# Loads issued ahead of three layer boundaries, a shortened GpSimd preamble, and two VectorE and TensorE details in a four-layer kernel

**Profiler page.** One profiled execution on the slowest core, in us unless ns is written; L12 is line 12 of the kernel. 1 busy time (PEld: TensorE's weight loads), 2 busy tenths in 40 slices (PEclk: granted clock), 3 DMA queues, 4 the chain that ended last, 5 costly groups with the idle time before them and its releaser, 6 DMA issues. The chain is left out here.

```text
span 2948.6 us, 38134 instructions
## 1 busy us (share of the span) xinstructions
PE 2660.3 (90%) x13672; PEld 1729.5 (59%) x13672; DVE 1635.5 (55%) x2390; ACT 989.1 (34%) x1823; POOL 1120.4 (38%) x879
## 2 busy tenths in 40 slices
PE   6979999999698699999999999877989989996887
PEld 4556666666355475666656666545656656664454
DVE  2768887877641433434434334214787878877512
ACT  3224333341222433525435344212323333332222
POOL 2866776677320000000000000005876757766200
PEclk9999999999899799999999999989999999998999
DMA  5556544545425100010000000043555545445124
GB/s 178 178 155 164 138 122 125 140 128 127 120 64 184 67 15 24 8 32 17 15 26 6 31 17 8 8 177 99 146 140 133 139 130 130 122 127 157 58 93 164
DMA packets 136971, 288.33 MB, mean 98 GB/s; under 512 B 11056, under 2 KB 54192, under 8 KB 135760
## 3 DMA queue, kind: packets, MB, share of 16 engines
q1 hardware_dynamic: 136784, 285.84, 33.5%
HBM read 241.79 MB, written 44.02 MB: 97 GB/s over the span
## 5 line engine op out<-in xcount | busy, mean ns | idle before, releaser
L1159 DVE TENSOR_TENSOR_SCAN r_ring<-V,r_ring 128x512 f32<-128x512 f32 x512 | 593.7, 1205 | 167.3 <-ACT V L917 159.5
L991 POOL TENSOR_TENSOR r_ring<-r_ring,r_kT 128x1020 f32<-128x1020 f32 x256 | 604.2, 2360 | 0.0
L1005 POOL TENSOR_TENSOR r_ring<-r_ring,r_rT 128x1024 f32<-128x1024 f32 x96 | 226.5, 2359 | 171.8 <-DVE r_ring L1159 171.8
L1637 POOL TENSOR_TENSOR l_xnew<-l_xtok,l_b 128x512 f32<-128x512 f32 x16 | 19.9, 1267 | 707.2 <-DMA x_after<-l_xnew 663.1
L980 POOL TENSOR_TENSOR r_m<-r_m,r_ext 128x1024 f32<-128x1024 f32 x80 | 173.9, 2175 | 203.4 <-DVE r_m L1139 203.4
L1346 PE MATMUL D<-l_xnT,l_w 128*128 128x256 f32 x1024 | 239.1, 388 | 13.2 <-DVE l_hidden L1693 7.2
L1424 PE MATMUL D<-l_w,l_hidden 128*128 128x512 f32 x512 | 232.1, 598 | 0.8 <-DVE l_hidden L1693 0.8
L1346 PEld LDWEIGHTS D<-l_xnT,l_w 128*128 128x128 f32 x1024 | 192.0, 192 | 65.3 <-issue 25.3
L1562 ACT ACTIVATE l_probs<-l_probs,l_small 128x512 f32<-128x512 f32 x256 | 182.4, 713 | 120.9 <-DVE l_small L1670 118.7
L754 PE MATMUL O<-r_ring,red 128*32 128x256 f32 x2048 | 163.2, 395 | 61.1 <-POOL r_ring L1005 24.6
L1164 DVE TENSOR_TENSOR r_ring<-r_ring,O 128x1024 f32<-128x1024 f32 x160 | 195.3, 1221 | 5.5
(11 more groups left out here) (218 smaller groups left out, 4701.6 us busy)
## 6 DMA issues: line engine op xcount, KB each, us to landing
r_ring<-v_rows SPq DMA_DIRECT2D x256, 512.0 KB
x_after<-r_xr SPq DMA_DIRECT2D x16, 512.0 KB, 6.9
l_w<-in_l_w SPq DMA_DIRECT2D x2, 4096.0 KB, 25.9
v_rows<-r_vb SPq DMA_DIRECT2D x256, 31.9 KB
r_xin<-in_x SPq DMA_DIRECT2D x8, 512.0 KB, 8.8
r_gc<-in_ctxT SPq DMA_DIRECT2D x8, 512.0 KB, 8.9
r_xr<-in_x SPq DMA_DIRECT2D x8, 512.0 KB, 8.0
l_xtok<-x_after SPq DMA_DIRECT2D x8, 512.0 KB, 3.8
```

What stands on the lines that cost most here:

```text
L991: pool.tensor_tensor(kv[:, :, 1:T], kv[:, :, 1:T], kT[parity][:, c:c + 1, 0:T - 1].broadcast_to([P, 4, T - 1]), ALU.mult).then_inc(s["kv"], 1)
L1005: pool.tensor_tensor(ring[g % RING][:, :, :], ring[g % RING][:, :, :], rT[st.parity][:, g // 4:g // 4 + 1, :].broadcast_to([P, 4, T]), ALU ...
L1159: dve.tensor_tensor_scan(half, wrep[:, :], half, 0.0, ALU.mult, ALU.add)\
```

**Old kernel.**

| what | value |
|---|---|
| time, median of 3 runs | 2956.77 us (2955.93 to 2960.7) |
| profiled execution: its own time, its span | 2950.46 us, 2948.6 us |
| mean granted TensorE clock | 0.967 of full |
| busy share: PE, PEld, DVE, ACT, POOL | 90%, 59%, 55%, 34%, 38% |
| first load of x (layer 0) issued at | 7.24 us |
| first TensorE matmul at | 16.82 us |
| one mix: DVE multiply (L1139), POOL add (L980) | 1220 ns, 2175 ns |

**Reference program.**

```python
def _L0_xattn_ref(x, state, ...):            # B 8, L 256, E 512, H 32 heads of S 16; _L2_xattn_ref is the same with its own weights
    xa = _ln(x, ln1_w, ln1_b)
    sx = concatenate([state[:, 1:2] - xa[:, :1], xa[:, :-1] - xa[:, 1:]], axis=1)
    xxx = tanh((xa + sx * maa_x) @ maa_w1).reshape(b, l, 5, DM)
    xxx = einsum('blfd,fde->blfe', xxx, maa_w2)
    xm = xa[:, :, None] + sx[:, :, None] * (maa_stack + xxx)      # five mixes: k, w, v, r, g
    w = exp(-exp(time_decay + tanh(xw @ td_w1) @ td_w2))
    r, k, v, g = xr @ Wr.T, xk @ Wk.T, xv @ Wv.T, silu(xg @ Wg.T)
    def step(s, rkvw):
        a = k_t[..., :, None] * v_t[..., None, :]
        out = einsum('bhi,bhij->bhj', r_t, u * a + s)
        return (a + w_t[..., :, None] * s, out)
    out = scan(step, s0, rkvw)                                    # over L
    x1 = x + (group_norm(out) * gn_w + gn_b) * g @ Wo.T
    xc = _ln(x1, ln2_w, ln2_b); sx2 = token shift of xc
    rr = sigmoid((xc + sx2 * ffn_maa_r) @ Wfr.T); kk = square(relu((xc + sx2 * ffn_maa_k) @ Wfk.T))
    return x1 + rr * (kk @ Wfv.T)
def _L1_xattn_ref(x, latents, ...):          # x is the context, latents the output of layer 0
    h = concatenate([x, latents], axis=1)
    q, kv = latents @ q_w + q_b, h @ kv_w + kv_b                  # 16 heads of 32
    attn_out = softmax(masked(q @ k.T / DH)) @ v @ out_w + out_b + latents
    return gelu(rmsnorm(attn_out) @ mlp_w1 + mlp_b1) @ mlp_w2 + mlp_b2 + latents
def _L3_xattn_ref(h_english, h_lojban, ...):
    q, k, v = h_english @ w_q.T, h_lojban @ w_k.T, h_lojban @ w_v.T
    context = softmax(q @ k.T / sqrt(h)) @ v
    return h_english + alpha * context @ w_o.T
x = _L0(x, ctx); x = _L1(ctx, x); x = _L2(x, ctx); return _L3(x, ctx)
```

**Modification.** Tiles that two layers use in turn (`pairs`, `wk`, `c`, `sx`, `xin0`, `l_par`, `front`) are now allocated once, outside the layers. On that ground SyncE issues the next layer's first loads inside the block of the layer before: x, parameters and most of the first weights for the recurrent layers (for layer 0 in the block of the constants), x and the `wk` and `wq` weights for the latent layer, and all inputs of three batches for the cross layer, whose other five batches have buffers of their own and are loaded at its start. The last guests' weights and contexts are loaded in step 6 as their tiles come free, no longer at the head of step 7. GpSimd clears its tiles behind the first norm's inverse root, and TensorE no longer waits for that. In step -1 VectorE does the add of each mix too. In the cross layer a product into a half of a PSUM buffer waits for the reading of that half alone.

```diff
+def load_first_x(sp, k, s, w, x_src):
+    sp.dma_start(as_tokens(k["xin0"]), x_src.rearrange("b (s p) e -> b p s e", p=P)[0]).then_inc(s["x_loaded"], 16)
+    sp.dma_start(front_views(k)[3], w["par"]).then_inc(s["weights"], 16)
+def load_first_weights(sp, k, s, w):
+    w1, td1, w2, _ = front_views(k)
+    sp.dma_start(w1[:, :, :], w["w1"].rearrange("(c p) n -> p c n", p=P)).then_inc(s["weights"], 16)
+    for i, dst in enumerate(v_rows_views(k)):
+        sp.dma_start(dst, w["WvT"].rearrange("(o p) n -> p o n", p=P)[:, 2 * i:2 * i + 2, :]).then_inc(s["weights_v"], 16)
+    sp.dma_start(w2[:, :, :], w["w2"]).then_inc(s["weights_a"], 16)
+    sp.dma_start(as_weights(k["wk"]), w["Wk"].rearrange("(c p) n -> p c n", p=P)).then_inc(s["weights_a"], 16)
+    sp.dma_start(td1[:, :, :], w["td1"].rearrange("(c p) n -> p c n", p=P)).then_inc(s["weights_a"], 16)
...
+def load_latent_first(sp, k, s, w, x_src):
+    sp.wait_ge(s["x_stored"], 16)
+    sp.dma_start(as_tokens(k["sx"]), x_src.rearrange("b (s p) e -> b p s e", p=P)[0]).then_inc(s["l_x"], 16)
+    sp.dma_start(as_weights(k["pairs"][0]), w["wk"].rearrange("(c p) n -> p c n", p=P)).then_inc(s["l_weights"], 16)
+    sp.dma_start(k["l_par"][:, :], w["par"]).then_inc(s["l_weights"], 16)
+    sp.dma_start(as_weights(k["pairs"][1]), w["wq"].rearrange("(c p) n -> p c n", p=P)).then_inc(s["l_weights_q"], 16)
...
+def cross_first(k):
+    parts = [k["sx"][:, :]] + ring_parts(k)
+    return [[as_tokens(parts[3 * i]), as_state(parts[3 * i + 1]), as_tokens(parts[3 * i + 2])] for i in range(3)]
+def load_cross(sp, s, n, buffers, x_src, keys, values):
+    xtok, kT, v = buffers
+    sp.wait_ge(s["x_stored"], 16 * B + 16 * (n + 1))
+    sp.dma_start(xtok, x_src.rearrange("b (s p) e -> b p s e", p=P)[n]).then_inc(s[f"x_in{n}"], 16)
+    wait_pieces(sp, s, 1, n)
+    sp.dma_start(kT, keys[n]).then_inc(s[f"x_in{n}"], 16)
+    sp.dma_start(v, values[n]).then_inc(s[f"x_in{n}"], 16)
...
+                def load_last_guests(st, g):
+                    n = st.n(-1)
+                    if g == 1:
+                        wait_apart(sp, s, s["k"], up_to(n, 1, 1))
+                        sp.dma_start(wk[:, :, :], guest["keys_w"]).then_inc(s["guest_w"], 16)
+                        wait_apart(sp, s, s["tanh_d"], up_to(st.n(0), 4, 4))
+                        load_context("xin0", [p.batch for p in pieces_here if p.home == "xin0"][0])
+                    elif g == 7:
+                        wait_apart(sp, s, s["v"], up_to(n, 1, 1))
+                        sp.dma_start(wv[:, :, :], guest["values_w"]).then_inc(s["guest_w"], 16)
+                    elif g == 10:
+                        wait_apart(sp, s, s["tanh_d"], up_to(n, 4, 4))
+                        load_context("xin1", [p.batch for p in pieces_here if p.home == "xin1"][0])
...
-                    if st.first_t == B - 1:
-                        n = st.n(0)
-                        wait_apart(sp, s, s["k"], up_to(n, 1, 1))
-                        wait_apart(sp, s, s["v"], up_to(n, 1, 1))
-                        wait_apart(sp, s, s["tanh_d"], up_to(n, 4, 4))
-                        load_guest_weights(wk, wv)
-                        for home in ("xin0", "xin1"):
-                            load_context(home, [p.batch for p in pieces_here if p.home == home][0])
...
+                        if st.first_t == B - 2:
+                            load_last_guests(st, g)
...
+                    if st.first_t == B:
+                        wait_apart(sp, s, s["shift_mixed"], up_to(st.n(1), 5, 5))
+                        wait_apart(sp, s, s["reduced"], up_to(st.n(1), NG, NG))
+                        load_next(sp)
...
-                pe.wait_ge(s["zeros"], up_to(layer, 5, 5))
...
-                pool.memset(decay[0][:, :, 0:1], 0.0).then_inc(s["zeros"], 1)
-                pool.memset(decay[1][:, :, 0:1], 0.0).then_inc(s["zeros"], 1)
-                pool.memset(th[:, :, :], 0.0).then_inc(s["zeros"], 1)
-                pool.wait_ge(s["zeros"], up_to(layer, 5, 3))
-                for half in range(2):
-                    row = DD * half + DM
-                    pool.memset(th[row:row + 1, 0:5, :], 1.0).then_inc(s["zeros"], 1)
-                pool.wait_ge(s["zeros"], up_to(layer, 5, 5))
...
+                        if st.first_t == -2:
+                            clear()
+                    elif j in TURN and st.ahead and st.wkv:
...
-                        dve.tensor_tensor(cm(mixed_in(st, turn)), dc, cm(sx), ALU.mult).then_inc(s["shift_mixed"], 1)
+                        m = cm(mixed_in(st, turn))
+                        dve.tensor_tensor(m, dc, cm(sx), ALU.mult).then_inc(s["shift_mixed"], 1)
+                        if st.first_t == -1:
+                            dve.wait_ge(s["shift_mixed"], up_to(n, 5, turn + 1))
+                            dve.tensor_tensor(m, m, ext[:, :, 1:T + 1], ALU.add).then_inc(s["mixed"], 1)
...
-                sp.wait_ge(s["x_stored"], 16)
-                sp.dma_start(xtok[0][:, :, :], xs[0]).then_inc(s["l_x"], 16)
-                load(wk, "wk", "l_weights")
-                sp.dma_start(par[:, :], w["par"]).then_inc(s["l_weights"], 16)
-                load(wq, "wq", "l_weights_q")
...
+                    if st.last:
+                        wait_apart(sp, s, s["l_nt_made"], up_to(n - 1, 1, 1))
+                        wait_apart(sp, s, s["l_stored"], 16)
+                        load_next(sp)
...
-                def load(n):
-                    i = n % DEEP
-                    sp.wait_ge(s["x_stored"], 16 * B + 16 * (n + 1))
-                    sp.dma_start(xtok[i][:, :, :], xs[n]).then_inc(s[f"x_x{i}"], 16)
-                    wait_pieces(sp, s, 1, n)
-                    sp.dma_start(kT[i][:, :, :], keys[n]).then_inc(s[f"x_kv{i}"], 16)
-                    sp.dma_start(v[i][:, :, :], values[n]).then_inc(s[f"x_kv{i}"], 16)
                 sp.dma_start(alpha[:, :], w["alpha"].partition_broadcast(P)).then_inc(s["x_weights"], 16)
-                for n in range(DEEP):
-                    load(n)
+                for n in range(len(ahead), B):
+                    load_cross(sp, s, n, (xtok[n][:, :, :], kT[n][:, :, :], v[n][:, :, :]), x_src, keys, values)
...
-                    if n + DEEP < B:
-                        load(n + DEEP)
...
-                    pe.wait_ge(s[f"x_x{i}"], 16 * (n // DEEP + 1))
+                    i = n
+                    pe.wait_ge(s[f"x_in{i}"], 48)
...
-                    if n >= 1:
-                        pe.wait_ge(s["x_y"], TT * n)
                     for tt in range(TT):
+                        if n >= 1:
+                            pe.wait_ge(s["x_y"], TT * (n - 1) + tt + 1)
...
+                load_first_x(sp, k, s, rw(0), t["x"])
                 for dst, name in ((k["ident"], "c_ident"), (k["red"], "c_red"), (k["centre"], "c_centre"),
                                   (k["same"], "c_same"), (k["mean"], "c_mean"),
                                   (k["keys_bias"], "l_keys_bias"),
                                   (k["stT"], "state_rows"), (k["s0"], "state_heads")):
                     sp.dma_start(dst[tuple([slice(None)] * len(dst.shape))], t[name]).then_inc(s["constants"], 16)
+                load_first_weights(sp, k, s, rw(0))
...
+        def latent_next(sp):
+            load_latent_first(sp, k, s, latent, scratch[0])
+        def recurrent_next(sp):
+            load_first_x(sp, k, s, rw(1), scratch[1])
+            load_first_weights(sp, k, s, rw(1))
+        def cross_next(sp):
+            for n, buffers in enumerate(cross_first(k)):
+                load_cross(sp, s, n, buffers, scratch[2], keys, values)
```

More of the change, by code:

```diff
@@ L277, in pipeline, with as_weights, as_state, as_tokens @@
         body(Step(layer, t))
-def rwkv_layer(nc, layer, k, sems, w, x_src, x_dst, v_rows, guest=None, products=None):
+def as_weights(x):
+    return x[:, 0:NC * E].rearrange("p (c n) -> p c n", n=E)
+def as_state(x):
+    return x.rearrange("p (j t) -> p j t", t=T)
+def as_tokens(x):
+    return x[:, :].rearrange("p (s e) -> p s e", e=E)
+def ring_parts(k):
+    return [k["pairs"][i // 2][:, 1024 * (i % 2):1024 * (i % 2) + 1024] for i in range(RING)]
+def front_views(k):
+    x, sizes = k["front"], (NC * 5 * DM, NC * DD, 6 * E // 2, NPAR * NC)
+    at = [sum(sizes[:i]) for i in range(len(sizes) + 1)]
+    parts = [x[:, at[i]:at[i + 1]] for i in range(len(sizes))]
+    return [p.rearrange("p (a b) -> p a b", a=a) for p, a in zip(parts, (NC, NC, 6, NPAR))]
@@ new lines, in v_rows_views @@
+def v_rows_views(k):
+    return [k["c"][:, 1024 * i:1024 * i + 1024].rearrange("p (o n) -> p o n", n=E) for i in range(2)]
+def load_first_x(sp, k, s, w, x_src):
[9 more added lines that the diff above has]
+    sp.dma_start(td1[:, :, :], w["td1"].rearrange("(c p) n -> p c n", p=P)).then_inc(s["weights_a"], 16)
@@ L282, in rwkv_layer @@
+def rwkv_layer(nc, layer, k, sems, w, x_src, x_dst, v_rows, load_next, guest=None, products=None):
```

(84 more changed lines are left out.)

**Forecast.** The prediction took TensorE, busy for 90% of the span, to bound the kernel and summed its waits taken away: 56.5 us, from 2957 to about 2901 us, range 2882 to 2924.

**Outcome.** Faster: a run takes 2.4% less time than it did.

| | before | after |
|---|---|---|
| time, median of 3 runs | 2956.77 us | 2884.35 us (2882.53 to 2891.79) |
| profiled execution: its own time, its span | 2950.46, 2948.6 us | 2882.53, 2880.7 us |
| mean granted TensorE clock | 0.967 | 0.976 |
| busy us of PE | 2660.3 | 2653.2 |

The ratio is 0.9758 (95% interval 0.9728 to 0.9788): 72.4 us less between the medians, 67.9 us between the two profiled spans. TensorE does the same matmuls; it is busy for 7.1 us less, and for the rest it waits less. The line of PE in 40 slices is at 9 in 26 slices before (the 35 above is a miscount) and in 30 after.

What follows compares the result with a forecast made beforehand.

Steps and rivals of the forecast that it cites:

- the guests' loads: Layers 0 and 2, last guests' loads moved from step 7's head into step 6: 23 of 28.6 us counted as gained.
- The cross layer: TensorE's 21.3 us of waits for x there: five later waits go, the first shrinks; 19 us with the clock's recovery.
- The latent layer's start: TensorE's wait at the start of the latent layer: 4 of 5.9 us counted as gained.
- The first norms: Starts of layers 0 and 2, costing 27.8 us: only the load leaves that path, giving 2 and 5.5 us.
- VectorE's adds: Recurrent layers, adds taken from GpSimd: 1.22 us for 2.175 per add, some 3 us over both layers.
- The slowing that was named as the way to a longer time: Recurrent layers: loads moved into steps 6 and 8 delay the scan's row loads; near 2970 us, chance of slower 0.02.

**Why the time fell by more than the sum of the prediction.**

**The main cause** is that TensorE no longer waits for loads: of 55.8 us (16.9 and 11.7 for the guests' loads, 21.3 and 5.9 for x) 5.0 are left, as waits for the end of a block. The largest part of the gain is the move of the last guests' loads from the head of step 7 into step 6. The kernel before with that move alone took 2922.89 us against 2958.74 us of the kernel before beside it: 35.9 us by the medians, of 74.3 for the whole change, and 32 (26 to 38) by the ratio.

The direction and the places were foreseen, and the price of the cross layer nearly; the time of 2884.35 us lies in the range of 2882 to 2924, near its lower end and 17 us under the forecast of 2901. That it lies in the range at all is partly luck: in the two profiled executions the terms gave some 76 us at their places in place of the 56.5 counted, and 8.6 us were lost again, for which the sum had no term.

**The term that was mis-sized: the guests' loads, counted as 23 of the 28.6 us that TensorE waited for them; step 7 became 33.9 us shorter over both layers.** The reason given was that VectorE works on during the wait, so that part of it comes back later, against which the clock recovers. VectorE did work on, but over both layers nothing came back by it. In window tables of the kernel before (us, busy time of PE, PEld, DVE, ACT, POOL, granted clock, DMA share, GB/s), each of the two waits, the first guest product behind it, and the stretch in which VectorE then stood still:

```profile
738.64:755.51 16.87, 0.00 (x1) 0.03 (x1) 12.00 (x16) 3.76 (x8) 8.51 (x6) 0.56 0.93 253
755.51:761.96 6.45, 6.45 (x20) 4.96 (x24) 0.00 (x0) 0.00 (x0) 0.00 (x0) 0.57 0.13 49
755.51:770.00 14.49, 13.09 (x56) 9.60 (x56) 0.00 (x0) 7.11 (x9) 0.00 (x0) 0.81 0.28 92
2684.00:2695.73 11.73, 0.01 (x2) 0.03 (x1) 10.84 (x16) 3.75 (x8) 7.62 (x6) 0.59 0.90 294
2695.73:2701.46 5.73, 5.73 (x12) 2.27 (x16) 1.17 (x1) 0.00 (x0) 0.00 (x0) 0.64 0.36 139
2696.90:2709.26 12.36, 11.21 (x40) 4.73 (x38) 0.01 (x2) 6.88 (x8) 0.00 (x0) 0.88 0.34 104
```

VectorE is busy for 12.00 and 10.84 us of the waits and then stands still, for 14.49 and 12.36 us behind them. Its scan waits there for ScalarE's copy of the decays, and ScalarE, whose order has the reading of the guest product ahead of that copy, waits for TensorE:

```profile
762.00 0.84 ACT L904 ACTIVATE r_m<-V,keys_bias 128x256 f32<-128x256 f32 x2 [19.57 <-PE V L686]
...
770.00 2.34 DVE L1159 TENSOR_TENSOR_SCAN r_ring<-V,r_ring 128x512 f32<-128x512 f32 x2 [18.47 <-ACT V L917]
```

Later in step 7 TensorE waited 11.9 us over both layers for VectorE to read the sums; with the guests' loads moved alone it waited 11.6, in two executions of the changed kernel 8.9 and 12.3. By layer it varies: with the loads moved alone it was 2.4 us less in layer 0 and 2.1 more in layer 2.

The pause also cost clock. The granted clock was 0.57 and 0.64 during the first guest product behind the waits, near the lower level of 1.2 GHz, after TensorE stood idle; the product took 6.45 and 5.73 us, and 3.62 and 3.60 us at a clock of 1.00 where no wait stood before it, 5.0 us in all. "[T]he default state is throttled, and activity releases the throttle", says the Trainium skill, "TensorE: Matmul & The Clock Gate", Part 1; the trace agrees, with 6.45 against 3.62 us for the same product. The waits' 28.6 and these 5.0 make 33.6 us; the steps 7 of eight executions, with late loads against early ones, differ by 33.9.

How much of the 33.9 the whole program keeps is less sure. With the loads put back at the head of step 7 of the changed kernel it took 2909.89 us, only 25.5 more by the medians and 20.7 by the ratios, though the steps 7 of its profiled execution were 36.5 us longer. Whether something is given back outside step 7, or executions only differ, stays open.

**What the wait hung on** was the time of issue. With 1 MB in place of 3 MB loaded at the head of step 7, TensorE still waited 16.2 and 14.2 us, and the load of the value weights landed 16.3 us after its issue; the last of the scan's row loads ahead of it released GpSimd 2.4 us before that. Issued in step 6 the load took 8.6 us and ended no wait. In layer 0 the waiting product does not even read the value weights: one count covers them and the key weights.

**The cross layer, counted as 19 us, gave 21.1.** The five waits for x between batches went, and the first fell from 8.7 to 3.5 us. With the first three batches' loads put back at the layer's start the stretch was 7.2 us longer and the first wait 10.8 us, so the buffers of their own gave the other 13.9. The finer wait on the halves of a PSUM buffer has no share that the trace shows: before the change TensorE never waited there for VectorE's reading.

**The latent layer's start, counted as 4 us, gave 7.1 up to its first store.** TensorE's wait fell from 5.92 to 1.52 us, as counted. The rest lies behind it: from the first transposes to the first projection it was 4.22 us and is 1.87, since the transposes after the shorter pause took 1.06 us in place of 1.97, and ScalarE's copy was waited for 0.80 us in place of 2.25.

**The first norms, counted as 2 and 5.5 us, gave 0.84 and 4.25.** In layer 0 x now lands inside the block of the constants, but that block ends later. Timeline of the changed kernel:

```profile
9.16 1.08 SPq L2057 DMA_DIRECT2D v_rows<-edge  x1
...
10.73 1.29 DVE L1140 BATCH_NORM_STATS2 r_small<-xin 128x6 f32<-128x512 f32 x2 [9.80 <-PEq L2046]
```

SyncE issues eight more DMAs ahead of the last one, which it reaches at 9.16 us in place of 4.50; the norm starts at 10.73 in place of 11.57, held by the end of the block and by no load.

**VectorE's adds, counted as 3 us, gave 7.8 at their place,** 3.4 us in layer 0's step -1 and 4.4 in layer 2's, by the traces: a shorter add, and products behind it that run faster (the second projection of layer 0 took 8.83 us, and 7.15 after). Putting the adds back on GpSimd gave 2892.81 us, 8.4 more by the medians, with intervals that overlap; what they are worth to the whole stays open. In layer 0 nothing of the early gains is seen at the store of batch 4: five executions with the adds on VectorE issued it at 721.5 to 726.9 us, the kernel before at 723.65 us.

**What was given back:** 8.6 us of the gains at the starts are gone later in the two executions compared. In layer 0 that is more than the spread of executions: from the second norm to the store of batch 4 two kernels without the loads issued ahead of the layers took 666.9 and 667.0 us, six executions with them 670.6 to 674.2; why is not known. In layer 2 the two groups overlap (663.5 and 667.4 against 665.4 to 671.3). There TensorE waits for the next batch's add on GpSimd, which stands behind the multiplies on the scan's row loads:

```profile
2008.34 8.80 PE L663 MATMUL D<-r_m,wk 128*128 128x256 f32 x32 [8.83 <-POOL r_m L1059]
```

It was 6.19 us before and 6.4 to 9.3 in six other executions, so this is no steady loss. The slowing that was named as the way to a longer time, row loads held up by the moved ones, did not come: TensorE waited 24.3 us in all for the scan's results from GpSimd, and 24.6 before, and step 6, into which the guests' loads moved, took 90.7 and 90.9 us from store to store, and 91.0 and 90.9 before.

**What to carry to other kernels.**

Price a wait of TensorE by its length and by the clock behind it. That a neighbour is busy during the wait is no reason to take something off; a later wait for that neighbour has to become shorter by it. Here VectorE was busy for 22.8 of the 28.6 us, then stood still behind the same product, and TensorE's later wait for it stayed as it was. When a load is late behind others on its queue, issue it earlier: cutting its bytes to a third left the wait. A load issued ahead of a block's end helps only as far as the block itself doesn't end later for it.

**What the runs showed of the hardware that was not expected.**

The same kernel ran into a lower clock in one execution and not in another, behind equal waits. In step 3 of layer 0 a projection took 7.17 us behind a wait of 1.38 us before the change, 8.86 us behind one of 1.74 us after it, and 7.17 us behind one of 1.73 us in a second execution of the changed kernel:

```profile
429.94 0.64 PE L754 MATMUL O<-r_ring,red 128*32 128x256 f32 x8 [1.38 <-DVE r_ring L1164]
430.51 7.17 PE L587 MATMUL D<-r_m,r_wr 128*128 128x256 f32 x32
```

```profile
426.76 0.64 PE L830 MATMUL O<-pair,red 128*32 128x256 f32 x8 [1.74 <-DVE pair L1247]
427.33 8.86 PE L663 MATMUL D<-r_m,r_wr 128*128 128x256 f32 x32
```

```profile
432.91 0.64 PE L830 MATMUL O<-pair,red 128*32 128x256 f32 x8 [1.73 <-DVE pair L1247]
433.48 7.17 PE L663 MATMUL D<-r_m,r_wr 128*128 128x256 f32 x32
```

The granted clock of that 16 us stretch was 1.00 before, 0.89 after and 1.00 in the second execution. Executions of the changed kernel lay between 2880.72 and 2891.79 us, so parts worth under 10 us were read from the traces, stage by stage; how much of that spread such dips make was not measured.
